# Diffusion by Horner's rule: X·U1 products made in the query stage, spreads run seven tiles ahead, U products in fp16 halves

## The diff under test

The two U1 products are moved ahead of the spreads: R X U1_0 + R R X U1_1 = R (X U1_0 + R (X U1_1)). `queries` makes X U1_0 and X U1_1 for every tile, with X and the weights split into fp16 halves (24 fp16 matmuls a tile), and splits all four U matrices. Each step of `diffuse` spreads what it is given and adds a stored term to it; the spreads run ahead of the tiles, seven in the first three turns and one in each turn up to t = 10, and the last turns have none. In step one, Xa1 U2_0 and Xa1 U2_1 are made from fp16 halves (2 + 24 matmuls a tile in place of 8 fp32 ones and 4 transposes); step two multiplies its weights with the stored Xa1 U2_1 and has no U product and no transposes of results. VectorE takes a row's maximum at the end of its turn instead of the middle, and ScalarE's halvings stand elsewhere between its copies.

```diff
-        ps_t, ps_qk = [m.bank(0), m.bank(1)], m.bank(2)
+        ps_t, ps_qk = [m.bank(0), m.bank(1)], [m.bank(2), m.bank(3)]
+        ps_p1, ps_p0 = [m.bank(4), m.bank(5)], [m.bank(6), m.bank(7)]
...
+            def turned(t, lane):
+                act.wait_ge(h_t_kept, t + 1)
+                wait(act, p0_done, t - 1)
+                act.activation(h_t16[:, lane, 0, :], h_t[:, lane, :], ACT.Copy).then_inc(h_t_high, 1)
+            def keep(t, lane, group):
+                act.wait_ge(p1_done, t + 1)
+                act.wait_ge(high_done, t + 1)
+                act.activation(p1[:, t, 0, :], ps_p1[lane], ACT.Copy).then_inc(p1_high, 1)
+                act.wait_ge(p0_done, t + 1)
+                wait(act, p0_stored[lane], group * 16)
+                act.activation(p0[:, lane, :], ps_p0[lane], ACT.Copy).then_inc(p0_kept, 1)
...
+                    split(t - NT + 4)
+            walk(act, tile, 2, head=2)
+            turned(NT - 1, 1)
+            keep(NT - 2, 0, NT // 2 - 1)
+            keep(NT - 1, 1, NT // 2 - 1)
...
+                dve.wait_ge(p1_high, t + 1)
+                dve.scalar_tensor_tensor(p1[:, t, 1, :], ps_p1[lane], 1.0, p1[:, t, 0, :], ALU.mult, ALU.subtract).then_inc(p1_low, 1)
...
+                pe.wait_ge(h_t_low, t + 1)
+                for which, ps, done in ((1, ps_p1, p1_done), (0, ps_p0, p0_done)):
+                    if which:
+                        wait(pe, p1_low, t - 1)
+                    else:
+                        wait(pe, p0_kept, t - 1)
+                    if first(t, 1):
+                        pe.wait_ge(u_low, 2 if which else 1)
+                    for k in range(KT):
+                        for a, b in ((0, 0), (0, 1), (1, 0)):
+                            last = pe.matmul(ps[lane], h_t16[:, lane, a, k * P:(k + 1) * P], weights[which][:, b, k * D:(k + 1) * D],
+                                             start=k == 0 and a == b, stop=k == KT - 1 and a == 1)
+                    last.then_inc(done, 1)
...
+        def spreads(t):
+            if not isinstance(t, int):
+                return [t + 5]
+            return {-1: [0, 1, 2], 0: [3, 4], 1: [5, 6]}.get(t, [t + 5] if t <= 10 else [])
...
+                if first_step and isinstance(t, int) and t == 12:
+                    sp.wait_ge(spread, NT)
+                    sp.wait_ge(step_stored, 16 * NT)
+                    sp.dma_start(src, step_rows.rearrange("(t p) a f -> p t a f", p=P)).then_inc(src_next, 16)
...
+            def finish_step(u):
+                pool.wait_ge(step_kept, u + 1)
+                pool.wait_ge(part_landed, u * 16 + 16)
+                pool.tensor_tensor(xt, xt, zt, ALU.add).then_inc(step_added, 1)
                 if first_step:
-                    pool.wait_ge(high_done, t)
-                    pool.tensor_tensor(halves[:, 1, :], xt, halves[:, 0, :], ALU.subtract).then_inc(low_done, 1)
-                pool.wait_ge(z_kept, t)
-                if first_step:
-                    pool.tensor_tensor(zt, zt, xa[:, t - 1, :], ALU.add).then_inc(y_done, 1)
-                else:
-                    pool.wait_ge(y_landed, t * 16)
-                    pool.tensor_tensor(zt, zt, y_old, ALU.add).then_inc(y_done, 1)
+                    pool.wait_ge(step_high, u + 1)
+                    pool.tensor_tensor(halves[:, 1, :], xt, halves[:, 0, :], ALU.subtract).then_inc(step_low, 1)
...
+            def turned_low(t):
+                if first_step and exists(t, -1):
+                    dve.wait_ge(x_high, t)
+                    dve.scalar_tensor_tensor(x_t16[:, 1, :], ps_t[1], 1.0, x_t16[:, 0, :], ALU.mult, ALU.subtract).then_inc(x_low, 1)
...
-                if exists(t, 2):
-                    row_max(t + 2, (lane + 2) % 3)
...
                 dve.tensor_scalar(e, spare, w, corr, ALU.is_equal, ALU.mult).then_inc(cut_done, 1)
+                if exists(t, 2):
+                    row_max(t + 2, (lane + 2) % 3)
+                turned_low(t)
...
-                halve(0)
-                if not exists(t, -1):
-                    for k in range(1, scalar_steps):
-                        halve(k)
-                    return
...
+                def keep_step(u):
+                    act.wait_ge(spread, u + 1)
+                    wait(act, step_ready, u)
+                    if first_step:
+                        if exists(t, -1) and not (isinstance(u, int) and u < 6):
+                            act.wait_ge(x_turned, t)
+                    else:
+                        wait(act, step_stored, u * 16)
+                    act.activation(xt, ps_x if isinstance(u, int) and u in (1, 3, 5) else ps_s, ACT.Copy,
+                                   scale=column(m.inv_degree[:, :], u)).then_inc(step_kept, 1)
...
                 keep_at(0)
                 keep_at(1)
-                act.wait_ge(spread, t)
-                if first_step:
-                    wait(act, xa_stored, (t - 1) * 16)
-                act.activation(xt, ps_x, ACT.Copy, scale=column(m.inv_degree[:, :], t - 1)).then_inc(xf_kept, 1)
-                if first_step:
-                    act.wait_ge(xf_kept, t)
-                    wait(act, xf_stored, (t - 1) * 16)
-                    act.activation(halves[:, 0, :], xt, ACT.Copy).then_inc(high_done, 1)
+                gather_excess(0)
                 keep_at(2)
+                choose_side(0)
+                keep_at(3)
+                gather_excess(1)
                 choose_side(1)
-                keep_at(3)
-                gather_excess(2)
-                act.wait_ge(xt_turned, t * 2 - 1)
-                act.activation(x_t, ps_t[0], ACT.Copy).then_inc(xt_kept, 1)
-                choose_side(2)
                 act.wait_ge(product, (t - 1) * 4 + 4)
                 if first_step:
-                    act.wait_ge(low_done, t)
-                act.activation(xt, ps_x, ACT.Copy, scale=of(before, INV_NORM)).then_inc(xa_kept, 1)
-                act.wait_ge(xt_turned, t * 2)
-                act.activation(x_t2, ps_t[1], ACT.Copy).then_inc(xt_kept, 1)
+                    for u in spreads(t)[:-1]:
+                        act.wait_ge(step_low, u + 1)
+                    wait(act, v_stored, (t - 1) * 16)
+                    act.activation(xt, ps_x, ACT.Copy, scale=of(before, INV_NORM)).then_inc(x_kept, 1)
+                else:
+                    wait(act, y_stored, (t - 1) * 16)
+                    act.activation(yt, ps_x, ACT.Copy, scale=of(before, INV_NORM)).then_inc(y_kept, 1)
+                gather_excess(2)
+                if first_step:
+                    act.wait_ge(x_turned, t)
+                    act.activation(x_t, ps_t[1], ACT.Copy).then_inc(x_t_kept, 1)
+                    act.activation(x_t16[:, 0, :], ps_t[1], ACT.Copy).then_inc(x_high, 1)
+                choose_side(2)
                 gather_excess(3)
+                choose_side(3)
+                for u in spreads(t)[-1:]:
+                    keep_step(u)
                 if first_step:
                     act.wait_ge(qk_done, t)
-                    act.activation(next_keys[:, tile_rows(t - 1)], ps_t[0][64:P, 0:P], ACT.Copy).then_inc(qk_kept, 1)
+                    act.activation(next_keys[:, tile_rows(t - 1)], ps_x[64:P, 0:P], ACT.Copy).then_inc(qk_kept, 1)
                     wait(act, q_stored, (t - 1) * 16)
-                    act.activation(q_stage, ps_t[0][0:64, 0:P], ACT.Copy).then_inc(qk_kept, 1)
-                act.wait_ge(u_used, t * 2)
-                wait(act, y_stored, (t - 1) * 16)
-                act.activation(zt, ps_z, ACT.Copy).then_inc(z_kept, 1)
-                choose_side(3)
+                    act.activation(q_stage, ps_x[0:64, 0:P], ACT.Copy).then_inc(qk_kept, 1)
+                    act.wait_ge(z_done, t)
+                    wait(act, y_stored, (t - 1) * 16)
+                    for u in spreads(t)[-1:]:
+                        act.wait_ge(step_added, u + 1)
+                    act.activation(zt, ps_t[0], ACT.Copy).then_inc(z_kept, 1)
+                for u in spreads(t)[-1:]:
+                    split_step(u)
+                if first_step:
+                    act.wait_ge(v_done, t)
+                    for u in spreads(t)[-1:]:
+                        act.wait_ge(step_low, u + 1)
+                    act.activation(xt, ps_t[1], ACT.Copy).then_inc(v_kept, 1)
...
+            def spread_part(u, part, parts):
+                odd = isinstance(u, int) and u in (1, 3, 5)
+                ps = ps_x if odd else ps_s
+                if part == 0:
+                    wait(pe, step_kept, u - 1 if isinstance(u, int) and u < 7 else u)
+                for j in range(part * NT // parts, (part + 1) * NT // parts):
+                    for k in range(2):
+                        pe.matmul(ps, m.adj_t[:, j, tile_rows(u)], src[:, j, k, :], start=j == 0 and k == 0, stop=False)
+                if part == parts - 1:
+                    pe.matmul(ps, m.eye16[:, :], src[:, u, 0, :], start=False, stop=False)
```

(194 more changed lines are left out.)

137 lines of the change are left out of this document (79 added, 58 removed).

## What the kernel has to compute

```python
def _adj_from_feats(Xa, W1, W2, W3):        # D_ATTN = 64
    logits = (Xa @ W1) @ W2 @ (Xa @ W3).T
    ...  # softmax, keep the largest entries that hold 0.9 of a row, softmax again

S = S + eye; R = S / S.sum(axis=1)
Xf, Xa = (X, X)
for s in range(2):
    A = _adj_from_feats(Xa, W1, W2, W3)      # 2048 x 2048
    Xf = R @ Xf
    Xa = A @ Xa
    Z = Z + (Xf @ U1s[s] + Xa @ U2s[s])      # U1s, U2s: 512 x 512 each
Y = layernorm(X + Z) * gamma + beta
```

## Where the time went without the edit

| | us |
|---|---|
| time, median of 3 (2604.07 to 2604.69) | 2604.42 |
| the profiled execution, its own time | 2605.19 |
| its span in the profile | 2603.4 |
| TensorE matmul busy in the span | 2150.5 (83%) |
| VectorE busy | 1556.3 (60%) |
| ScalarE busy | 1350.5 (52%) |
| GpSimd busy | 397.8 (15%) |

### Its profile

The page is one execution under the profiler, slowest core; times in us unless marked ns, Lnnn a source line. Parts: engine busy times, 40 slices in busy tenths (PEclk is TensorE's granted clock), DMA queues, the critical chain, the costliest instruction groups (busy, mean ns, idle before and its releaser), DMA issues. The chain is left out here.

```text
span 2603.4 us, 29893 instructions
## 1 busy us (share of the span) xinstructions
PE 2150.5 (83%) x8779; PEld 949.8 (36%) x8779; DVE 1556.3 (60%) x3372; ACT 1350.5 (52%) x1985; POOL 397.8 (15%) x224
## 2 busy tenths in 40 slices
PE   4969999987658999999966898989889308997799
PEld 2532222223323444444423344444434103443344
DVE  3138999971447677776618878787877275112111
ACT  2437777751357777777437767676673135201200
POOL 0001111113102222222210101101011130000300
PEclk9979999988868999999977999989999758999899
DMA  5320001003110000000040000000000316020000
GB/s 205 142 78 0 33 0 33 1 0 109 37 42 14 27 27 27 27 23 26 26 178 7 18 10 17 18 9 18 9 17 17 141 65 258 0 85 0 9 26 30
DMA packets 50943, 117.69 MB, mean 45 GB/s; under 512 B 4808, under 2 KB 9800, under 8 KB 46728
## 3 DMA queue, kind: packets, MB, share of 16 engines
q1 hardware_dynamic: 47984, 114.92, 12.2%
q10 hardware_dynamic: 2848, 1.58, 0.2%
HBM read 86.00 MB, written 30.47 MB: 45 GB/s over the span
## 5 line engine op out<-in xcount | busy, mean ns | idle before, releaser
L530 DVE SCALAR_TENSOR_TENSOR arena<-arena,scratch 128x1024 f32<-128x1024 f32 x256 | 312.8, 1284 | 38.1 <-ACT arena L507 38.1
L507 ACT ACTIVATE arena<-arena,scratch 128x1024 f32<-128x1024 f32 x256 | 273.1, 1138 | 94.3 <-PE banks L579 84.0
L573 PE MATMUL banks<-arena,scratch 128*64 128x512 f32 x1024 | 240.2, 608 | 33.4 <-DVE arena L530 26.6
L1304 PE MATMUL banks<-arena 128*128 128x512 f32 x512 | 248.5, 636 | 2.0 <-ACT arena L1233 2.0
L992 DVE SCALAR_TENSOR_TENSOR scratch<-arena 128x2048 int8<-128x2048 f32 x80 | 240.9, 3011 | 1.1
L1312 PE MATMUL banks<-arena 128*128 128x512 f16 x1024 | 230.1, 384 | 0.0
L1269 PE MATMUL banks<-arena 64*128 64x512 f32 x256 | 144.0, 711 | 69.5 <-ACTq L1210 54.0
L1301 PE MATMUL banks<-arena 128*128 128x512 f16 x768 | 178.3, 386 | 0.0
L962 POOL TENSOR_TENSOR arena<-arena 128x2048 f32<-128x2048 f32 x32 | 144.6, 4518 | 150.1 <-DVE arena L1075 150.1
L1182 ACT ACTIVATE scratch<-arena 128x2048 int8<-128x2048 f32 x80 | 159.7, 1997 | 1.2
L1191 ACT ACTIVATE scratch<-arena 128x2048 int8<-128x2048 f32 x80 | 159.2, 1990 | 0.0
(11 more groups left out here) (244 smaller groups left out, 3304.2 us busy)
## 6 DMA issues: line engine op xcount, KB each, us to landing
arena<-in_adj_t SPq DMA_DIRECT2D x16, 1024.0 KB, 4.9
arena<-in_adj SPq DMA_DIRECT2D x16, 1024.0 KB, 7.4
arena<-u_rows SPq DMA_DIRECT2D x4, 2048.0 KB, 9.7
x_rows<-arena SPq DMA_DIRECT2D x8, 1024.0 KB, 4.3
y_rows<-arena SPq DMA_DIRECT2D x32, 256.0 KB, 2.0
arena<-x_rows SPq DMA_DIRECT2D x2, 4096.0 KB, 18.3
arena<-in_x SPq DMA_DIRECT2D x4, 1024.0 KB, 14.4
arena<-in_x SPq DMA_DIRECT2D x1, 4096.0 KB, 16.2
```

What stands on the lines that cost most here:

```text
L507: act.activation(weights[:, slot * 4 + q, :], u_all[r % 2][:, q, :], ACT.Exp, bias=bias).then_inc(exp_done, 1)
L530: dve.scalar_tensor_tensor(w, w, d_at(m.dst_floor, t, quad * 4 + q), m.adj_t[:, t, half * HALF:(half + 1) * HALF], ALU.max, ALU.mult).then ...
L573: pe.matmul(ps_sum[pair][64 * q:64 * q + 64, c * BANK:(c + 1) * BANK], own[:, slot, (2 * pair + q) * HD:(2 * pair + q + 1) * HD], weights[ ...
L1304: last = pe.matmul(ps_x, at[:, g % 3, j * P:(j + 1) * P], xa[:, 4 * g + j, :], start=first, stop=final)
```

## A guess before measuring

The prediction took TensorE to bound both diffusion steps, with VectorE becoming step two's bound after the change. Its terms, 85 - 8 - 88 - 8 = -19 us, gave 2585 us, range 2540 to 2630, with chances 0.57 faster and 0.34 slower.

## On the chip

Slower: a run takes 5.8% more time than it did.

The changed kernel takes 2756.0 us (2753.45 to 2756.5) against 2604.5 for the kernel before: 1.0575 times as long, with a 95% interval of 1.0563 to 1.0588. It is slower by 151 us.

A forecast was written before the change was run, and what follows sets the result against it.

The forecast's parts named there:

- The query stage gets 87 us of TensorE work and costs 85: Query stage: 384 added fp16 matmuls add 87 us on TensorE; some idle time fills, weight loading and splitting come on top: +85 us.
- Step one: 1.9 us a turn less on TensorE, most of it eaten, -8 us: Step one: TensorE loses 1.9 us a turn; the new order of copies and VectorE's low half eat most: -8 us.
- Step two: 9 us a turn off TensorE, then VectorE bounds at 35.9 us, -88 us: Step two: some 41 us a turn loses 9 on TensorE, but VectorE bounds at 35.9: 5.5 a turn, -88 us over 16.
- The starts of the steps: Starts of both steps: no separate term; step one's -8 us only noted that its first turns have seven spreads.
- The end is 8 us shorter: End of the kernel, after step two's turns: a shorter end, -8 us.
- The way to a slower kernel that was named: ScalarE's search behind the finished product holds step two near 39 us a turn, step one pays for longer copies: 2630 us.

## Afterwards

### Why the prediction was wrong

The change was forecast to save 19 us (2585 us) and cost 151 (2756 us). The main cause is the order of GpSimd's in-order list. In each turn VectorE finishes the cut of a tile (which of its weights stay), GpSimd makes the masked add (it adds up the masked weights of the tile), and TensorE's whole turn hangs on that sum. The changed kernel put another GpSimd instruction ahead of the masked add: the addition of the stored term to a spread, which waits for a copy that ScalarE makes only at the end of its search. With only these two exchanged, the changed kernel took 2626.7 us: 129 of the 151 us are this order. In terms of the forecast, which missed by 171 us, the other 42 are mostly a term for step two that was 26 us too large and 20 us at the starts of the steps that had no price, less 4 us by which the query stage cost less.

- **The query stage gets 87 us of TensorE work and costs 85.** Right. The stage ends 81 us later (738.6 to 820.0 us). In its middle TensorE is never idle (70.0 of 70 us): a tile takes 6.51 us, of which the 24 new matmuls are 5.3. The splitting of the weights held TensorE once, for 6.6 us.
- **Step one: 1.9 us a turn less on TensorE, most of it eaten, -8 us.** Wrong as timed, right in the sum of the work. The 15 turns between the first and the last masked add took 27 us more, 37.5 us each where they have a spread. With the masked add first they took 8.5 us less than before the change. TensorE lost the work, but waited: in one turn the masked add began 8.7 us after VectorE's cut.
- **Step two: 9 us a turn off TensorE, then VectorE bounds at 35.9 us, -88 us.** This is the step that failed. The work went (TensorE busy 66% instead of 90%) and the bound was read rightly: the last three turns, which have no spread, took 35.7 us each, and with the masked add first all turns took 36.2 on average, with VectorE busy 309.3 of 340 us. But the new turn was summed from the busy time of TensorE and VectorE alone, and the new instruction on GpSimd, an engine busy 15% of the span, was given no place in any list. It held the masked add for 12.3 us in a turn, and the turns with a spread took 44.3 us instead of 41. The term was also too large by itself: step two lost 62 us with the order mended, since the turns of before took 40.4 us on average between the masked adds (605.6 / 15), not 41.4, and there are 15 such intervals, not 16.
- **The starts of the steps were given no price of their own.** The forecast saw the seven spreads in the first three turns of a step, but only inside its -8 us for step one. In the changed kernel 13 us more than before pass ahead of the first masked add of step one and 24 ahead of that of step two. With the masked add first it is still 6 and 14. There ScalarE's copies of the spreads, which stand inside its search, wait for TensorE 10.5 us at the one start and 16.3 at the other. That these waits are the whole rest was not tried.
- **The end is 8 us shorter.** About right: 6.5 us after the last masked add of step two, and 8.1 with the masked add first.
- **The way to a slower kernel that was named** was ScalarE's search behind the finished product, at 39 us a turn in step two and 2630 us in all. Its direction was right, its mechanism was not the one at work: with ScalarE's order untouched and only GpSimd's changed, the turns fell to 36.2 us. In step two ScalarE's order mattered through what GpSimd waited for. With the copy of the spread moved ahead of the last halving of the search, and GpSimd's order left as it was, the kernel took 2687.9 us in a single run, and in most turns the masked add followed the cut again.

What stays with the order mended is 20 us over the kernel before: 81 for the query stage and 20 for the two starts, against 62 and 8.5 from the turns and 8 at the end (the sum by the spans is 22). The largest price is the query stage. With two thirds of its products left out as well (those with a low half, so X U1_0 and X U1_1 are less exact), the kernel took 2597.7 us, 0.3% faster than before the change. The products were priced rightly, but the time does not go one for one with them: the stage lost 26 us for 57 us of matmuls, since a tile then takes 4.75 us for copies and splits.

Rows of the profile before the change pointed at the danger:

```profile
L962 POOL TENSOR_TENSOR arena<-arena x32: 4498/4519/4547, 797.9 to 2010.5; 128x2048 f32<-128x2048 f32 x32
its engine sat idle before it (us, times) until:
  DVE arena L1075: 150.1, 4
...
  PE banks L1292: 10.2, 5
```

The masked add (L962, 32 times) was released by VectorE's cut in 4 cases only; in the others it came straight behind another GpSimd instruction. It cost little there, since TensorE still had a spread to work on: in one turn of step two the masked add began 3.9 us after the cut, and over both steps TensorE waited for it 10.2 us (L1292, the last row). But GpSimd's list already held the masked add back there, and the change put an instruction into it that waits longer. The Trainium skill says of this, in PSUM — Partial Sum Buffer, section "Engine vs sequencer instructions": "ScalarE/VectorE/GpSimdE queues are strict FIFO." The traces agree: in the changed kernel GpSimd sat idle for 10.9 us ahead of the spread's addition, though after the first 1.1 of them the input of the masked add was ready.

### What to carry to other kernels

When a change puts an instruction on an engine with much idle time, ask not what it costs but what it waits for, and what stands behind it in that engine's list: a busy share of 15% says nothing when the head of the list waits for the end of another engine's turn. Put what is released early and awaited by the bounding engine first, and what is released late and needed late behind it. In the trace the sign is a dependent instruction with no idle time of its own ahead of it, straight behind one with a long wait on an engine that its own input doesn't come from. It costs time where the bounding engine then waits for it: 116.9 us in eight turns of step two in the changed kernel, against 10.2 us in all in the kernel before, which showed the same sign.

### What the runs showed of the hardware

GpSimd and VectorE held each other up. The masked add (GpSimd) takes 4.50 us in every turn of the kernel that makes it ahead of the spread's addition, where VectorE meanwhile takes the row maximum out of the banks; in one turn of the changed kernel's step two it starts 0.35 us into one of VectorE's halvings (1723.87 to 1726.41; a halving is one pass of the search for the cut) and takes 6.54, and the next halving (L1113, 2.34 us when alone) then takes 5.77. It ends at 1730.76, and 4.50 us before that the halving was all but over (1726.26): it looks as if the one had waited for the end of the other, and the next halving in turn for the end of the masked add. The Trainium skill states this in SBUF — State Buffer, section "SBUF: two separate sides": when VectorE's instruction has two inputs in SBUF and GpSimd's reads SBUF, as here, the two engines share a pair of ports under an exclusive lock, and the later one waits for the whole instruction of the other. The durations here agree.

TensorE's clock added to the wait. Windows of the changed kernel around one wait of step two (length, busy time of PE, PEld, DVE, ACT and POOL, granted clock, DMA share, GB/s):

```profile
1712.00:1716.00 4.00, 4.00 (x19) 1.68 (x18) 2.44 (x2) 3.87 (x6) 0.00 (x0) 1.00 0.12 41
1716.00:1731.00 15.00, 0.39 (x2) 0.18 (x2) 10.21 (x13) 7.28 (x13) 9.04 (x2) 0.62 0.18 56
1731.00:1736.00 5.00, 5.00 (x17) 2.74 (x17) 4.89 (x7) 3.36 (x5) 0.00 (x0) 0.50 0.00 0
1742.00:1752.00 10.00, 10.00 (x28) 4.74 (x27) 8.99 (x48) 6.35 (x12) 0.00 (x0) 1.00 0.00 0
```

After 15 us with two matmuls TensorE starts again at a granted clock of 0.50 (1.2 of 2.4 GHz): the 16 matmuls of half a spread take 5.65 us, against 3.63 for the half just ahead of the wait, at 1.00. It comes with the wait, some 2 us of that turn, and became less with it: over the steady part of step two the granted clock was 0.80 in the changed kernel and 0.86 with the masked add first.
